# Reordering the steps of TensorE, ScalarE and VectorE in the two attention layers of a graph network

## The edit

Only the order of steps changes, and which engine does a few of them. On TensorE, once a graph in the masked layer and twice in the unmasked one, a group of transposes changes place with a projection or with the turning of the inverse sums. In the unmasked layer the evictions are dealt out anew (ScalarE does seven of a graph's twelve copies of transposed probabilities where it did six, VectorE five where it did six), and ScalarE's and VectorE's lists are reordered. The order of the PSUM banks follows TensorE's.

```diff
--- before.py
+++ after.py
@@ -1066,7 +1066,7 @@
                         order += [("ht", b + 1, 0), ("ht", b + 1, 1), ("o", u - 2), ("t", u - 1, 0), ("q", u + 2),
                                   ("t", u - 1, 1), ("t", u - 1, 2), ("k", u + 2), ("t", u - 1, 3)]
                     elif g == 1:
-                        order += [("t", u - 1, 0), ("q", u + 2), ("t", u - 1, 1), ("o", u - 2), ("t", u - 1, 2),
+                        order += [("t", u - 1, 0), ("t", u - 1, 1), ("q", u + 2), ("o", u - 2), ("t", u - 1, 2),
                                   ("t", u - 1, 3), ("k", u + 2), ("turn", b - 1, 0), ("v", b + 1, 0),
                                   ("turn", b - 1, 1)]
                     else:
@@ -1075,10 +1075,10 @@
                 else:
                     if g == 0:
                         order += [("ht", b + 1, 0), ("ht", b + 1, 1), ("o", u - 2), ("t", u - 1, 0), ("t", u - 1, 1),
-                                  ("q", u + 2), ("t", u - 1, 2), ("k", u + 2), ("t", u - 1, 3), ("y", b - 2, 1)]
+                                  ("t", u - 1, 2), ("q", u + 2), ("k", u + 2), ("t", u - 1, 3), ("y", b - 2, 1)]
                     elif g == 1:
-                        order += [("t", u - 1, 0), ("t", u - 1, 1), ("o", u - 2), ("inv", b - 1, 0), ("t", u - 1, 2),
-                                  ("v", b + 1, 0), ("k", u + 2), ("t", u - 1, 3), ("q", u + 2), ("inv", b - 1, 2),
+                        order += [("t", u - 1, 0), ("t", u - 1, 1), ("o", u - 2), ("t", u - 1, 2), ("inv", b - 1, 0),
+                                  ("k", u + 2), ("v", b + 1, 0), ("t", u - 1, 3), ("q", u + 2), ("inv", b - 1, 2),
                                   ("inv", b - 1, 1)]
                     else:
                         order += [("q", u + 2), ("o", u - 2), ("k", u + 2), ("t", u - 1, 0), ("t", u - 1, 1),
@@ -1474,32 +1474,32 @@
                 else:
                     if g == 0:
                         split_ht(b + 1)
+                        exponentials(u, 3)
+                        make_sbias(b + 1)
+                        store_mix(u - 2)
+                        store_pt(u - 1, 2)
+                        exponentials(u + 1, 0)
+                        store_qk(u + 2, 0)
+                        store_qk(u + 2, 1)
+                        exponentials(u + 1, 1)
+                        store_pt(u - 1, 3)
+                        exponentials(u + 1, 2)
+                    elif g == 1:
+                        spread_inv(b - 1)
+                        store_pt(u - 1, 0)
                         store_mix(u - 2)
                         exponentials(u, 3)
-                        store_pt(u - 1, 0)
                         exponentials(u + 1, 0)
-                        store_qk(u + 2, 0)
-                        exponentials(u + 1, 1)
-                        store_pt(u - 1, 2)
-                        store_qk(u + 2, 1)
-                        exponentials(u + 1, 2)
-                        make_sbias(b + 1)
-                    elif g == 1:
-                        store_pt(u - 1, 1)
-                        spread_inv(b - 1)
-                        store_mix(u - 2)
-                        exponentials(u, 3)
                         split_att(b - 1, 0)
-                        exponentials(u + 1, 0)
                         exponentials(u + 1, 1)
                         store_qk(u + 2, 1)
                         store_pt(u - 1, 3)
+                        store_qk(u + 2, 0)
                         exponentials(u + 1, 2)
-                        store_qk(u + 2, 0)
+                        split_att(b - 1, 2)
+                        normalise(b + 2)
                         split_att(b - 1, 1)
-                        split_att(b - 1, 2)
                     else:
-                        normalise(b + 2)
                         store_qk(u + 2, 0)
                         store_mix(u - 2)
                         exponentials(u, 3)
@@ -1671,37 +1672,36 @@
                 else:
                     if g == 0:
                         split_ht(b + 1)
+                        store_pt(u - 1, 0)
+                        read_scores(u + 1, 0)
+                        store_pt(u - 1, 1)
+                        read_scores(u + 1, 1)
                         invert_sums(b - 1)
-                        read_scores(u + 1, 0)
-                        read_scores(u + 1, 1)
-                        store_pt(u - 1, 1)
                         read_scores(u + 1, 2)
-                        store_pt(u - 1, 3)
                         read_scores(u + 1, 3)
                         finish(b - 2, 1)
                     elif g == 1:
                         norm_start(b + 2)
-                        store_pt(u - 1, 0)
+                        store_pt(u - 1, 1)
                         read_scores(u + 1, 0)
                         weigh_att(b - 1, 0)
+                        store_pt(u - 1, 2)
                         read_scores(u + 1, 1)
-                        store_pt(u - 1, 2)
                         split_att(b - 1, 0)
+                        read_scores(u + 1, 2)
                         store_v(b + 1, 0)
-                        read_scores(u + 1, 2)
+                        read_scores(u + 1, 3)
+                        weigh_att(b - 1, 2)
                         weigh_att(b - 1, 1)
-                        weigh_att(b - 1, 2)
-                        read_scores(u + 1, 3)
+                        split_att(b - 1, 2)
                         split_att(b - 1, 1)
-                        split_att(b - 1, 2)
                     else:
                         read_scores(u + 1, 0)
                         read_scores(u + 1, 1)
+                        read_scores(u + 1, 2)
                         store_pt(u - 1, 0)
-                        read_scores(u + 1, 2)
+                        read_scores(u + 1, 3)
                         store_v(b + 1, 1)
-                        store_pt(u - 1, 3)
-                        read_scores(u + 1, 3)
                         finish(b - 1, 0)
 
         @block.tensor
@@ -1855,8 +1855,8 @@
                         transpose_probs(u - 1, 3)
                     elif g == 1:
                         transpose_probs(u - 1, 0)
+                        transpose_probs(u - 1, 1)
                         project_qk(u + 2, 0)
-                        transpose_probs(u - 1, 1)
                         mix(u - 2)
                         make_scores(u + 1)
                         transpose_probs(u - 1, 2)
@@ -1882,8 +1882,8 @@
                         make_scores(u + 1)
                         transpose_probs(u - 1, 0)
                         transpose_probs(u - 1, 1)
+                        transpose_probs(u - 1, 2)
                         project_qk(u + 2, 0)
-                        transpose_probs(u - 1, 2)
                         project_qk(u + 2, 1)
                         transpose_probs(u - 1, 3)
                         project_out(b - 2, 1)
@@ -1892,10 +1892,10 @@
                         transpose_probs(u - 1, 1)
                         mix(u - 2)
                         make_scores(u + 1)
+                        transpose_probs(u - 1, 2)
                         turn_inv(b - 1, 0)
-                        transpose_probs(u - 1, 2)
+                        project_qk(u + 2, 1)
                         project_v(b + 1, 0)
-                        project_qk(u + 2, 1)
                         transpose_probs(u - 1, 3)
                         project_qk(u + 2, 0)
                         turn_inv(b - 1, 2)
```

## The computation

```python
def _L1_gnn_ref(input_graph, adj, Wq, bq, Wk, bk, Wv, bv, beta):      # masked
    q = _split_heads(input_graph @ Wq + bq)
    k = _split_heads(input_graph @ Wk + bk)
    v = _split_heads(input_graph @ Wv + bv)
    scores = jnp.einsum('bhqd,bhkd->bhqk', q, k) / jnp.sqrt(jnp.asarray(HD, input_graph.dtype))
    adj_e = adj[:, None, :, :]
    scores = scores + beta * adj_e
    scores = jnp.where(adj_e > 0, scores, jnp.asarray(-9000000000000000.0, scores.dtype))
    probs = jax.nn.softmax(scores, axis=-1)
    out = jnp.einsum('bhqk,bhkd->bhqd', probs, v)
...
def _L2_gnn_ref(x, encoding_bias, Wq, Wk, Wv, bv, Wo, bo):            # not masked
    q = (x @ Wq.T).reshape(B, N, NUM_HEADS, HEAD)
    k = (x @ Wk.T).reshape(B, N, NUM_HEADS, HEAD)
    v = (x @ Wv.T + bv).reshape(B, N, NUM_HEADS, HEAD)
    a = jnp.einsum('bnhd,bmhd->bhnm', q, k) * SCALE + encoding_bias[:, None, :, :]
    pad_mask = jnp.all(a == 0, axis=-1)
    a = jnp.where(pad_mask[..., None], -jnp.inf, a)
    a = jax.nn.softmax(a, axis=-1)
    a = jnp.nan_to_num(a)
    o = jnp.einsum('bhnm,bmhd->bnhd', a, v).reshape(B, N, HIDDEN)
    return o @ Wo.T + bo
...
h = jnp.maximum(_layernorm(x, axis=-1), 0.0)
x = x + _L1_gnn_ref(h, adj, ...)
h = jnp.maximum(_layernorm(x, axis=-1), 0.0)
x = x + _L2_gnn_ref(h, adj, ...)
```

## Baseline

| what | value |
|---|---|
| time, median of 3 runs | 3075.98 us (3075.36 to 3078.37) |
| profiled execution, its own time | 3077.0 us |
| its span | 3075.3 us |
| busy, share of the span: TensorE matmuls | 2991.9 us, 97% |
| TensorE weight loads | 2770.0 us, 90% |
| VectorE | 2298.1 us, 75% |
| ScalarE | 1977.5 us, 64% |
| GpSimd | 2077.7 us, 68% |
| mean granted clock of TensorE | 0.987 |

### Profiler output for the unedited kernel

How to read it: one execution, slowest core, us unless ns; L and a number is a source line. 1 busy time by engine, 2 the same in 40 slices (tenths; PEclk the granted TensorE clock), 3 DMA queues, 4 the chain that set the end, 5 groups by cost and what they waited for, 6 DMA issues and landing times. The chain is left out here.

```text
span 3075.3 us, 75307 instructions
## 1 busy us (share of the span) xinstructions
PE 2991.9 (97%) x24512; PEld 2770.0 (90%) x24512; DVE 2298.1 (75%) x7931; ACT 1977.5 (64%) x5781; POOL 2077.7 (68%) x2453
## 2 busy tenths in 40 slices
PE   8999997999999999799999999989999999999998
PEld 8999997888888887688888888879999999999998
DVE  6777776788888887677777777767777776777776
ACT  4444444888898988788888888864444443333333
POOL 6888886343434443577777777757888886666665
PEclk9999998999999999899999999989999999999999
DMA  5444443677777776555565555553333332222222
GB/s 179 138 138 137 138 138 111 237 249 253 249 251 251 251 253 236 194 201 202 201 211 205 200 202 208 203 173 102 112 115 114 112 112 81 94 95 95 95 95 78
DMA packets 329747, 515.43 MB, mean 168 GB/s; under 512 B 26512, under 2 KB 215184, under 8 KB 329360
## 3 DMA queue, kind: packets, MB, share of 16 engines
q1 hardware_dynamic: 329360, 510.63, 49.5%
HBM read 184.95 MB, written 75.50 MB: 85 GB/s over the span
## 5 line engine op out<-in xcount | busy, mean ns | idle before, releaser
L1386 ACT ACTIVATE l_probs<-l_neg_scores,l_neg_max 128x256 f32<-128x256 f32 x1536 | 766.8, 505 | 10.5 <-DVE l_neg_max L1564 6.2
L1564 DVE CUSTOM_DVE_ANT_0 l_neg_scores<-l_s_ps,l_sbias 128x256 f32<-128x256 f32 x1536 | 568.7, 419 | 137.2 <-PE l_s_ps L1765 137.2
L742 DVE TENSOR_TENSOR l_proj<-l_proj_ps,l_bias 128x384 f32<-128x384 f32 x576 | 319.8, 555 | 291.5 <-PE l_proj_ps L883 288.3
L540 POOL TENSOR_TENSOR l_proj_lo<-l_proj,l_proj_hi 128x384 fp32r<-128x384 f32 x384 | 387.5, 1016 | 79.5 <-ACT l_proj_hi L616 79.4
L883 PE MATMUL l_proj_ps<-l_w_hi,l_ht_hi 128*128 128x384 f32 x1728 | 397.9, 338 | 6.4 <-DVE l_proj L742 6.4
L883 PE MATMUL l_proj_ps<-l_w_lo,l_ht_hi 128*128 128x384 f32 x1728 | 393.6, 335 | 0.0
L883 PE MATMUL l_proj_ps<-l_w_hi,l_ht_lo 128*128 128x384 f32 x1728 | 393.1, 335 | 0.0
L1777 PEld LDWEIGHTS l_m_ps<-l_ident_r,l_probs_r 128*128 128x128 f32 x3072 | 298.6, 141 | 51.6 <-issue 34.5
L1574 DVE COPY l_probs_t<-l_m_ps 128x512 f32<-128x512 f32 x448 | 301.7, 685 | 56.4 <-PE l_m_ps L1777 51.9
L1256 POOL TENSOR_TENSOR l_fold<-l_neg_scores 128x1024 f32<-128x1024 f32 x96 | 228.0, 2376 | 164.5 <-DVE l_neg_max L1564 160.2
L1777 PE MATMUL l_m_ps<-l_ident_r,l_probs_r 128*128 128x128 f32 x3072 | 331.6, 246 | 5.0 <-DMA l_probs_r<-l_probs 4.9
(11 more groups left out here) (161 smaller groups left out, 7351.7 us busy)
## 6 DMA issues: line engine op xcount, KB each, us to landing
l_probs_r<-l_probs SPq DMA_DIRECT2D x768, 256.0 KB, 2.8
l_h_r<-graph_h SPq DMA_DIRECT2D x124, 384.0 KB, 3.0
graph_adj<-in_adj SPq DMA_DIRECT2D x160, 256.0 KB, 3.1
graph_x<-x SPq DMA_DIRECT2D x96, 384.0 KB, 3.9
x<-graph_out SPq DMA_DIRECT2D x95, 384.0 KB, 3.3
l_res<-x SPq DMA_DIRECT2D x64, 384.0 KB, 4.2
l_adjt<-in_adj_t SPq DMA_DIRECT2D x64, 256.0 KB, 3.8
graph_x<-in_x SPq DMA_DIRECT2D x32, 384.0 KB, 3.7
```

Source lines behind the costliest of these rows:

```text
L540: pool.tensor_tensor(proj_lo[:, m, t], proj[:, m, t], proj_hi[:, m, t].bitcast(F32), ALU.subtract).then_inc(proj_split, 1)
L742: nc.vector.tensor_tensor(proj[:, m, t], proj_ps[n % 2][:, 0:D], bias[:, b // graphs * mats + ORDER[m]], ALU.add).then_inc(proj_stored, 1)
L1386: nc.scalar.activation(probs[u % 2][:, n, t], neg_scores[u % 2][:, n, t], ACT.Exp, bias=neg_max[b % 2][:, head, t:t + 1], scale=-1.0, accu ...
L1564: nc.vector.tensor_tensor_reduce(neg_scores[u % 2][:, n, t], s_ps[n][:, t], sbias[b % 2][:, t], -scale, LARGE, ALU.add, ALU.min, neg_max[b ...
```

## Expected

TensorE, issuing back to back in both attention layers, was taken as the bound. About 0.00 for the unmasked layer and at most +1.9 us for the masked were taken together as about +1 us, giving 3077 us, range 3070 to 3088.

## Measured

New time over old: 1.0028, so close to no change.

The kernel after takes 3086.12 us (median of 12 runs, 3079.71 to 3089.74) against 3076.52 us for the kernel before (12 runs): ratio 1.0028, 95% interval 1.0020 to 1.0036. That is slower by about 8.6 us (the ratio's 0.28%, with an interval of 6.2 to 11.1 us; the two medians differ by 9.6), a small difference and clear of noise. The profiled executions differ by 7.3 us (spans 3082.6 and 3075.3 us).

The account below looks back on a forecast made before the run.

Parts of the forecast that it names:

- the likeliest case: Whole kernel: time within 0.2% of before, chance 0.70, against 0.12 for faster and 0.18 for slower.
- every bank would still come free some 0.3 us ahead: Unmasked layer: following ScalarE's new order by durations, buffers TensorE wants come free some 0.3 us or more ahead.
- the opposite outcome: Unmasked layer: ScalarE frees a PSUM bank or finishes a block too late; TensorE waits 0.5 us in 32 graphs, +16 us.
- ScalarE's greater load: Unmasked layer: ScalarE takes over one 0.58 us eviction per graph, so some 22.7 of 24.79 us, off TensorE's path.
- a change from transposes to matmuls: TensorE: three matmuls behind transposes take 0.43 us, without such a change 0.36, so one change costs about 0.07.
- a lone group of four: TensorE: four lone transposes take 0.29 us, four more in a row 0.36, as the lone group hides its first weight load.
- joining is neutral: TensorE: a group joined to a row saves 0.07 us and gives 0.07 back, net zero.
- the sum was predicted as zero: Unmasked layer: one group joined per graph, 32 times about 0.00 us.
- at most 0.06 us a graph: Masked layer: the group joined stood ahead of the mix; gives back up to 0.06 us, 32 times, +1.9 us at most.

## Looking back

### Why the prediction missed a small slowdown

The forecast was 3077 us, most likely within 0.2% of before, with a range of 3070 to 3088 us. The kernel took 3086.1 us, 0.28% slower (0.20 to 0.36). The range holds it; the likeliest case was wrong. That the range holds it is luck in part: its largest term, the wait told next, is not in the sum of the forecast.

**Main cause, the late PSUM bank.** With two of its semaphore waits counted for the new order and nothing else changed, the new kernel's ratio to the old falls from 1.0028 to 1.0006 (0.9998 to 1.0015), and the unmasked layer's period from 24.926 to 24.733 us: 0.193 us a graph, 31 x 0.193 = 6.0 us. The change does blocks 0, 2, 1 of the attention and puts the normalisation (1.2 us on ScalarE) between the splits of blocks 2 and 1, while `split_att` waits for `CT * b + g + 1` on a counter. That was right for blocks done as 0, 1, 2. `split_att` makes the high part of a block on ScalarE and then the low part on VectorE, and the low part empties the block's PSUM bank. On VectorE the counter counts the high parts made, and for block 2 done second the wait means "all three". So VectorE leaves block 2's bank unfreed until ScalarE has come back from the normalisation to block 1. TensorE wants that bank for the keys and starts them 1.26 us behind the scores, where 1.07 was usual; the weight loads of the keys were idle for 14.1 us in 27 graphs with this as the cause, against 9.0 before, and again 9.0 with the count corrected. Moving ScalarE's split of block 1 ahead of the normalisation gave the same 24.733.

The step of the prediction that failed is its estimate that every bank would still come free some 0.3 us ahead. It followed ScalarE's new order by durations. By those the split of block 2 is in time: in the profiled execution ScalarE had done its part at 1623.91 us, and the keys were due at 1625.70. But VectorE waits for a count, idle for 2.19 us, and began its part only at 1625.41. The price named for the opposite outcome, a wait of 0.5 us a graph and 3092 us, had the right kind and was 2.6 times too large. It was filed under ScalarE's greater load, which was not the reason: both cures leave that load as it is. The load itself was foreseen well enough, 22.7 us of a period expected and 22.34 busy.

**Joining transposes saves next to nothing.** The prediction held that a change from transposes to matmuls costs 0.07 us and that a lone group of four is 0.07 cheaper than four more in a row, so that joining is neutral. This held: breaking a row of twelve transposes in the masked layer, with the copy out of its bank moved along, gave 21.660 us a graph against 21.661. The page "TensorE: Matmul & The Clock Gate" of the Trainium skill (section Back-to-back issue gap) gives about 81 ns for each matmul of 128 columns in a stream of weight loads and matmuls; the trace agrees in rows (eight in 0.64 us, 80 ns each), and a lone group of four takes 0.29 us, 73 ns each. In the unmasked layer the sum was predicted as zero; with the wait cured its period is 0.053 us shorter than before, 31 x 0.053 = 1.6 us gained. The stretch with the joined row gave 0.01 of it (5.23 to 5.22 us in the graphs read). The rest lies elsewhere, for example where transposes now stand ahead of the turning of the inverse sums and the keys ahead of the values, for which the prediction had no term; no run separates it.

**The masked layer.** The prediction allowed at most 0.06 us a graph, because there the joined group had stood ahead of the mix, and the projection, now ahead of the mix, keeps its own slow start. With the masked part alone the period rose by 0.079 us, 2.4 us in all. The direction and the reason stand in the rows: before the mix, four transposes took 0.38 us and now the projection's last third takes 0.45 in place of 0.36, so the 0.09 ahead of a mix is paid by whoever stands there, and what is left is the dearer place in the row. From mix to mix this part grew by 0.06 us (7.53 and 7.55 in turn before, 7.60 after), which is the most that the prediction allowed. The other 0.02 came in a row of twelve that the change leaves alone: before, it took 0.97 us in every other graph and 1.00 in the rest, after, 0.99 to 1.00 in nearly all; why is open.

**The ends of the unmasked layer were left out of the sum.** In its second graph TensorE's mix now waits 1.19 us for transposes that ScalarE copies and VectorE did before; before, it hardly waited. In TensorE's timeline of the new kernel:

```profile
1288.75 1.15 PE L1777 MATMUL l_m_ps<-l_ident_r,l_probs_r 128*128 128x128 f32 x12
1291.09 1.07 PE L1794 MATMUL l_m_ps<-l_probs_t,l_v 128*32 128x256 f32 x16 [1.19 <-ACT l_probs_t L1396]
```

No output projection fills that place yet, as it does later. From the third transposition of h to the fourth this made 25.41 us of 24.49, and 25.3 to 25.5 in every trace with the new unmasked layer against 24.3 to 24.5 with the old: +0.9 in the pair. The drain, from the last transposition of h to the next layer, is 0.9 longer in the profiled pair; it took 62.4 to 62.8 us in the four traces with the old layer, 63.5 and 64.2 with the new one and its wait, 62.1 and 62.9 with the wait cured. Of the 3.3 us that filling the layer took longer in that pair, 2.4 are chance: it is the wait for one transfer of probabilities, 0.23 and 2.62 us in the pair, and in the six other traces 0.89, 0.91 and 3.51 with the old unmasked layer, 0.79, 1.92 and 3.63 with the new.

The sum: 2.4 (masked) + 6.0 - 1.6 (unmasked, wait and gain) + 0.9 + 0.9 (its ends) - 0.4 (the ends hold three of the 31 periods, whose 0.14 us each is counted already) = 8.2 us, against 8.6 measured with an interval of 6.2 to 11.1. With the wait cured, 2.4 - 1.6 + 0.9 = 1.7 us stand against 1.8 measured (interval 0.6 less to 4.6 more than before). The two cures were measured on the whole kernel, the ends only read from traces.

### What to carry to other kernels

When the order of steps changes, read every wait that counts on a shared semaphore with the new order in hand: a count that meant "this block" can silently come to mean "all blocks", with right results and a bank held too long. A cost charged to one kind of neighbour must be weighed against what the same move takes away, and can be tested by adding one such change on purpose. And where a few buffers are used in turn, moving one engine's step means moving the eviction that frees its buffer: one left behind cost 0.67 us in each graph, more than any order of TensorE gained.

### What the runs showed of the hardware beyond expectation

A steady stream can be read finer than its time: periods over 28 or 29 graphs agreed within 0.002 us between executions of different kernels with the same layer (21.739 to 21.741 us in four, 24.733 in two), while single executions of one kernel spread over 13 us. The busy row of TensorE showed only part of the wait, 24.80 us busy of 24.91, so 0.11 of 0.19 us, because the modelled end of the scores (1.15 us long, with the next start usually at 1.07) covers 0.08; the list of waits of the matmuls had one entry of 0.4 us for it. The waits of the weight loads named it with its cause in all 27 graphs, 14.1 us, of which 9.0 were there before the change too. The page "Perfetto Trace Analysis" of the Trainium skill (section Optimization Strategy) says that the same gap coming again on the engine that should be saturated can mean too little SBUF or PSUM for the next tile. Here the gap of 0.19 us in each graph was of that look, and a corrected count removed it with the same four banks.
